# Down product, query projections, first score maxima and second gated feed-forward of a two-layer kernel: work re-ordered and re-assigned between engines

## The diff under test

In the down and query stage the program of each engine is unrolled and put in another order. Each down pair of a batch shares one PSUM bank and is added to `X` by one instruction. The row maxima of batch 0 are made between the down products of batches 4 to 7, in banks 2 and 3. The projection of batch 6 and the transposes and projection of batch 7 are moved into the first body of the attention. The low part of the queries is taken straight from PSUM. Clearing the stacks and the value tile moves from GpSimd to ScalarE, and so does the copy of `sel`, from VectorE. In the second feed-forward ScalarE applies Silu instead of Sigmoid; even inner tiles are multiplied by VectorE out of PSUM, odd ones as before by GpSimd after a copy of up by ScalarE; the input is turned one block at a time inside the loop. The quantisation of h goes in five parts (256, 256, 512, 512, 512 rows) instead of four of 512, the last two of them rounded by ScalarE alone. The last two output products of the attention go to two banks.

```diff
-FIRST_MAXIMA = (2, 0, 2, 0, 2, 10)
+FIRST_MAXIMA = ((0, 0), (0, 0), (0, 0), (0, 0), (0, 2), (2, 2), (2, 2), (2, 4))
...
+X8_AT = ((0, 4), (1, 4))
+H_PARTS = ((0, 256, 3), (256, 512, 3), (512, 1024, 3), (1024, 1536, 0), (1536, 2048, 0))
...
+            sp.wait_ge(s_("k_out"), 64)
+            sp.wait_ge(s_("stacks_clear"), 1)
+            load_keys(0, 0)
+            first_queries(0)
+            for b in range(1, 3):
+                sp.wait_ge(s_("stacks_clear"), b + 1)
+                load_keys(b, b)
+            first_queries(1)
+            first_queries(2)
...
-            pool.wait_ge(s_("oi_used"), B)
-            for z in range(3):
-                pc.step(pool.memset(KS[0:96, z].rearrange("p u e k -> p (u e k)").bitcast(F32), 0.0))
-                pool.sem_inc(s_("stacks_clear"), 1)
-                if z < 2:
...
-            with pool.Fori(0, TC) as c:
-                for k in range(IC):
...
-                    pool.wait_ge(s_("up_ready"), 3 + n + 1)
-                    pool.tensor_tensor(GU[:, k, ds(TW * c, TW)], SA[:, k % 3], SU[:, k % 3], ALU.mult).then_inc(s_("h_ready1"), 1)
+            def odd_products(c):
+                for k in range(1, IC, 2):
+                    pool.wait_ge(s_("silu_ready"), IC * c + k + 1)
+                    pool.wait_ge(s_("up_ready"), 2 + IC // 2 * c + k // 2 + 1)
+                    pool.tensor_tensor(GU[:, k, ds(TW * c, TW)], SA[:, k % 3], SU[:, k // 2], ALU.mult).then_inc(s_("h_odd"), 1)
...
-                query_turn(2 * i + 4, 0, True, True, True)
-            vc.leave(2)
-            def maxima(b, n):
+            def residual(b):
+                dve.wait_ge(s_("d_ps"), b + 1)
+                xb = X[:, 2 * b:2 * b + 2, :].rearrange("p a d -> p (a d)")
+                vc.step(dve.scalar_tensor_tensor(xb, bank(b % 2), col(57), xb, ALU.mult, ALU.add))
+                dve.sem_inc(s_("d_read"), 1)
+                if b < B - 1:
+                    batch_variance("q", b, b % 2)
...
+            def query_low(b):
+                dve.wait_ge(s_("qh_ready"), b + 1)
+                for g in range(DC):
+                    last = dve.scalar_tensor_tensor(KL[:, b, g], bank(7 - b % 2)[:, g * S:g * S + S], bqk[:, 0, g:g + 1], KH[:, b, g], ALU.add, ALU.subtract)
+                last.then_inc(s_("q_parts"), 1)
...
+            for b in range(4):
+                o_parts(b)
+            residual(0)
+            o_parts(4)
+            query_norm(0)
+            residual(1)
+            o_parts(5)
+            query_norm(1)
+            residual(2)
+            o_parts(6)
             vc.step(dve.memset(MN[:, :, :], 0.0))
             dve.sem_inc(s_("sm_free"), 2)
-
-            def first_maxima(i):
-                for n in range(sum(FIRST_MAXIMA[:i]), sum(FIRST_MAXIMA[:i + 1])):
-                    maxima(0, n)
-
-            for b in range(B, B + 3):
-                query_turn(b, b % 2, False, b == B, False)
-                first_maxima(2 * (b - B))
-                query_turn(b, b % 2, False, False, True)
-                first_maxima(2 * (b - B) + 1)
-            dve.wait_ge(s_("q_parts"), B)
+            query_norm(2)
+            query_low(0)
+            residual(3)
+            o_parts(7)
+            for b in range(4, B):
+                first_maxima(b, 0)
+                query_norm(b - 1)
+                query_low(b - 3)
+                residual(b)
+                first_maxima(b, 1)
+            max_parts(0)
+            batch_variance("q", B - 1, 1)
+            query_low(B - 3)
...
+                    if queries and h == 0:
+                        query_norm(B - 1)
+                    if queries and h == 3:
+                        query_low(B - 2)
+                    if queries and h == 9:
+                        query_low(B - 1)
...
-            dve.sem_inc(s_("silu_ready"), 3)
-            dve.sem_inc(s_("up_ready"), 3)
-            dve.sem_inc(s_("h_ready1"), 3)
-            def silu(c, k):
...
-                dve.wait_ge(s_("sg_ready"), n + 1)
-                dve.scalar_tensor_tensor(SA[:, k % 3], bank(2 * (k % 3)), rsx[:, 0, k:k + 1], SG[:, k % 3], ALU.mult, ALU.mult).then_inc(s_("silu_ready"), 1)
...
+            def even_product(c, k):
+
+                dve.wait_ge(s_("silu_ready"), IC * c + k + 1)
+                dve.wait_ge(s_("g8_ps"), 2 * IC * c + 2 * k + 2)
+                dve.scalar_tensor_tensor(GU[:, k, ds(TW * c, TW)], bank(2 * (k % 3) + 1), rsx[:, 1, k:k + 1], SA[:, k % 3], ALU.mult, ALU.mult).then_inc(s_("h_even"), 1)
...
+            def pair(c, k):
+                even_product(c, k)
                 if k >= 2:
                     h_max(c, k - 2)
...
+                    h_max(c, k - 1)
+                elif c > 0:
...
+            def h_part(i):
+
+                at, end, own = H_PARTS[i]
+                if own:
+                    dve.tensor_scalar(HI[:, IC - own:IC, at:end], GU[:, IC - own:IC, at:end], col(51), None, ALU.mult).then_inc(s_("h8_half"), 1)
+                    dve.wait_ge(s_("h8_half"), i + 1)
+                dve.wait_ge(s_("h8_ready"), i + 1)
+                dve.tensor_scalar(HQ[:, :, at:end], HI[:, :, at:end], Q8, -Q8 - 1.0, ALU.min, ALU.max).then_inc(s_("hq_ready"), 1)
...
+            h_part(0)
+            h_part(1)
             vc.step(dve.tensor_scalar(col(52), col(50), tg[:, 3:4], None, ALU.mult))
             dve.wait_ge(s_("rd_ps"), 1)
             vc.step(dve.tensor_scalar(RD[:, :], bank(7)[:, 0:D], col(52), None, ALU.mult))
-            dve.sem_inc(s_("y8_read"), 8)
...
+            dve.sem_inc(s_("rd_read"), 1)
+            h_part(2)
+            y_tiles(0, 2)
+            h_part(3)
+            y_tiles(2, 6)
+            h_part(4)
+            y_tiles(6, NT)
...
-                        last = act.activation(KH[:, ds(b - 3, 1), g, :], src.unsqueeze(1), ACT.Identity, bias=bqk[:, 0, g:g + 1])
-                    last.then_inc(s_("qf_ready"), 1)
...
+            def place_query(b):
+
+                act.wait_ge(s_("qt_ps"), b + 1)
+                cp(QTr[:, b % 2].rearrange("p c d -> p (c d)"), bank(4 + b % 2)).then_inc(s_("qt_sb"), 1)
+
...
+            def clear_stack(z):
+
+                act.activation(KS[0:96, z].rearrange("p u e k -> p (u e k)").bitcast(F32), ones[0:96, 0:1].broadcast_to([96, PAIRS * S]), ACT.Copy, scale=0.0).then_inc(s_("stacks_clear"), 1)
+
+            def place_sel(z):
+
+                act.activation(KS[96:128, z].rearrange("p u e k -> p (u e) k"), sel[96:128].unsqueeze(2).broadcast_to([32, HEADS, S]), ACT.Copy).then_inc(s_("sel_placed"), 1)
...
+                v = VX[:, :].rearrange("p z c h v -> p (z c h) v")[:, :, DK:DK + 1]
+                act.activation(v, ones[:, 0:3 * QT * HEADS].unsqueeze(2), ACT.Copy).then_inc(s_("values_clear"), 1)
+
+            for b in range(B - 1):
+                round_o(b)
+            place_query(0)
+            round_o(B - 1)
+            place_query(1)
+            act.wait_ge(s_("oi_ready"), B)
+            clear_stack(0)
+            query_high(0)
+            clear_stack(1)
+            act.wait_ge(s_("sel_ready"), 1)
+            for b in range(2, B - 1):
+                place_query(b)
+                query_high(b - 1)
+                if b == 2:
+                    clear_stack(2)
+                    clear_values()
+                elif b < 6:
+                    place_sel(b - 3)
+            def place_max(b, slot, half_, at=6):
...
+                    if queries and h == 1:
+                        query_high(B - 2)
+                    if queries and h == 3:
+                        place_query(B - 1)
+                    if queries and h == 6:
+                        query_high(B - 1)
...
-                n = IC * c + k
-                act.wait_ge(s_("g8_ps"), n + 1)
-
...
-                act.activation(SG[:, k % 3], bank(2 * (k % 3)), ACT.Sigmoid, scale=rsx[:, 0, k:k + 1]).then_inc(s_("sg_ready"), 1)
...
-                act.activation(SU[:, k % 3], bank(2 * (k % 3) + 1), ACT.Copy, scale=rsx[:, 1, k:k + 1]).then_inc(s_("up_ready"), 1)
...
+                act.wait_ge(s_("g8_ps"), 2 * IC * c + 2 * k + 1)
+                if k % 2:
+                    act.wait_ge(s_("h_even"), IC // 2 * c + (k + 1) // 2)
+                else:
+                    act.wait_ge(s_("h_odd"), IC // 2 * c + k // 2 + 1)
+                act.activation(SA[:, k % 3], bank(2 * (k % 3)), ACT.Silu, scale=rsx[:, 0, k:k + 1]).then_inc(s_("silu_ready"), 1)
+                if k % 2:
+                    act.wait_ge(s_("g8_ps"), 2 * IC * c + 2 * k + 2)
+                    act.activation(SU[:, k // 2], bank(2 * (k % 3) + 1), ACT.Copy, scale=rsx[:, 1, k:k + 1]).then_inc(s_("up_ready"), 1)
+
+            load_table(ACT.Silu)
...
+            for at, end, other in H_PARTS:
+                act.activation(HI[:, 0:IC - other, at:end], GU[:, 0:IC - other, at:end], ACT.Copy, scale=sc[:, 51:52]).then_inc(s_("h8_ready"), 1)
...
-                for n in range(sum(FIRST_MAXIMA[:i]), sum(FIRST_MAXIMA[:i + 1])):
-                    smax(0, n, 0)
-
```

(133 more changed lines are left out.)

187 lines of the change are left out of this document (65 added, 122 removed).

## The program it belongs to

```python
x = x + tanh(g_ffn[0]) * ffn0(layernorm(x))        # ends in o @ w_down.T, o quantised to 16 bits
x = x + tanh(g_xattn[1]) * attention1(layernorm(x), ctx, ctx, ...)
x = x + tanh(g_ffn[1]) * ffn1(layernorm(x))        # x is 8 x 256 x 256

def attention1(q, k, v, ...):                      # 16 heads of 16
    Q, K, V = proj(q, Wq, bq), proj(k, Wk, bk), proj(v, Wv, bv)
    attn = softmax(einsum('bhqd,bhkd->bhqk', Q, K))
    return einsum('bhqk,bhkd->bhqd', attn, V) @ Wo.T + bo

def ffn1(x):                                       # inner width 704, kept as 768
    xq = fake_quant(x)                             # 8 bits, one scale from max|x|
    h = silu(xq @ Wg.T) * (xq @ Wu.T)
    h = fake_quant(h)                              # one scale from max|h| over all of h
    return h @ Wd.T
```

## Where the time went without the edit

| | |
|---|---|
| time, median of 3 runs | 514.14 us (513.82 to 516.22) |
| the profiled execution's own time | 516.18 us |
| its span | 514.2 us |
| busy in the span: TensorE, VectorE, ScalarE, GpSimd | 406.8, 389.9, 319.4, 170.5 us |
| first down matmul of the first feed-forward | at 222.99 us |
| first exponential of the second attention | at 300.58 us |
| 290 to 300 us: TensorE, VectorE, ScalarE busy; granted clock | 4.99, 7.85, 2.64 us; 0.50 |
| first transposes of the second feed-forward's input | at 442.27 us |
| first gate and up matmul of the second feed-forward | at 444.42 us |
| its overall maximum over the inner maxima | at 487.85 us |
| its first down matmul | at 492.91 us |

### One profiled run, no edit

One profiled execution on the slowest core, in us unless ns is written; L12 is line 12 of the kernel. 1 busy time (PEld: TensorE's weight loads), 2 busy tenths in 40 slices (PEclk: granted clock), 3 DMA queues, 4 the chain that ended last, 5 costly groups with the idle time before them and its releaser, 6 DMA issues.

```text
span 514.2 us, 8291 instructions
## 1 busy us (share of the span) xinstructions
PE 406.8 (79%) x2630; PEld 250.8 (49%) x2630; DVE 389.9 (76%) x765; ACT 319.4 (62%) x489; POOL 170.5 (33%) x149
## 2 busy tenths in 40 slices
PE   2999899399999299269797588999999986558564
PEld 1888788255443034157685134555555543222143
DVE  2689867656879979978986876789888824469984
ACT  3647488767378769573234167787777872359640
POOL 2010399120037875201941700011101000149836
PEclk9999999699999879779999669999999998679879
DMA  6930102240000000000342102102220000000013
GB/s 215 353 87 0 42 1 81 82 141 30 1 2 0 0 1 0 0 1 1 97 134 72 47 0 64 45 23 58 61 61 1 0 1 1 0 0 1 0 42 122
DMA packets 35070, 24.06 MB, mean 47 GB/s; under 512 B 3552, under 2 KB 34400, under 8 KB 34912
## 3 DMA queue, kind: packets, MB, share of 16 engines
q1 hardware_dynamic: 34464, 23.67, 15.4%
q10 hardware_dynamic: 576, 0.00, 0.1%
HBM read 17.37 MB, written 6.29 MB: 46 GB/s over the span
## 4 chain that ended last, share of the span: by engine, by line
PE 44%; DVE 32%; issue 11%; ACT 8%; POOL 2%; DMA 1%; DVEq 1%; POOLq 0%; SPq 0%; ACTq 0%
PE PS L1420 8%; PE PS L1543 5%; DVE GU L811 5%; PE PS L1513 5%; PE PS L1531 4%; PE PS L1564 3%; PE PS L1489 3%; PE PS L1288 3%; PE PS L1316 2%; PE PS L1334 2%; DVE gmx L694 2%; DVE gmx L704 2%; DVE GU L746 2%; DVE GU L699 2%; PE PS L1501 2%
## 5 line engine op out<-in xcount | busy, mean ns | idle before, releaser
L811 DVE TENSOR_REDUCE GU<-PS 128x2 f32<-128x512 f32 x128 | 82.4, 682 | 18.1 <-PE PS L1513 16.6
L1420 PE MATMUL PS<-KQ,W 128*128 128x512 f16 x396 | 91.3, 390 | 4.1 <-ACT GU L1156 2.3
L1216 ACT ACTIVATE GU<-PS 128x512 f32<-128x512 f32 x128 | 73.4, 597 | 24.3 <-PE PS L1531 22.7
L1420 PEld LDWEIGHTS PS<-KQ,W 128*128 128x128 f16 x396 | 38.8, 100 | 52.6 <-issue 5.3
L357 POOL TENSOR_TENSOR brstd<-bvare,half 128x2 f32<-128x2 f32 x16 | 14.1, 884 | 143.9 <-DVE bvare L866 110.1
L1513 PE MATMUL PS<-GU 96*128 96x512 f16 x128 | 50.2, 414 | 12.2 <-DVE GU L811 8.3
L992 ACT ACTIVATE GU<-PS 128x512 f32<-128x512 f32 (+1 forms) x64 | 40.0, 656 | 23.2 <-PE PS L1420 12.8
L1531 PE MATMUL PS<-GU 128*128 128x256 f16 x256 | 49.7, 279 | 1.6 <-ACT GU L1216 1.1
L418 POOL TENSOR_TENSOR GU<-GU 128x1024 int32<-128x1024 int32 x12 | 28.1, 2358 | 32.7 <-DVE GU L699 32.7
L1489 PE MATMUL PS<-W,GU 128*128 128x256 f16 x288 | 33.9, 280 | 4.6 <-DVEq L763 4.6
L464 POOL TENSOR_TENSOR GU<-GU 128x512 f32 x24 | 30.4, 1285 | 19.0 <-DVE GU L937 19.0
(11 more groups left out here) (207 smaller groups left out, 884.4 us busy)
## 6 DMA issues: line engine op xcount, KB each, us to landing
GU<-k_scratch SPq DMA_DIRECT2D x48, 64.0 KB, 2.5
GU<-q_scratch SPq DMA_DIRECT2D x24, 128.0 KB, 2.6
k_scratch<-KQ SPq DMA_DIRECT2D x4, 512.0 KB, 5.4
q_scratch<-KQ SPq DMA_DIRECT2D x32, 64.0 KB, 1.7
out<-H SPq DMA_DIRECT2D x16, 128.0 KB, 1.7
GU<-in_ctx SPq DMA_DIRECT2D x4, 256.0 KB, 3.8
GU<-in_mask_BxS_ik SPq DMA_DIRECT2D x1, 1024.0 KB, 9.5
ui<-in_ctx SPq DMA_DIRECT2D x4, 256.0 KB, 4.9
```

The costliest lines, as they stand in the source:

```text
L811: dve.tensor_reduce(NMX[:, c, 2 * u:2 * u + 2], bank(c).rearrange("p (e k) -> p e k", e=2), AX.X, ALU.max, negate=True).then_inc(s_("sm_fr ...
L1216: act.activation(PT[:, u, e].rearrange("p c q -> p (c q)"), bank(2 + e), ACT.Exp).then_inc(s_("pt_ready"), 1)
L1420: last = mm(out_, W0[:, n, wz, d * 768 + j * P:d * 768 + j * P + P], XT[xz][:, d, TW * c:TW * c + TW], start=(e == 0 and d == 0), stop=(e ...
```

## Timing with the edit

Faster: a run takes 4.7% less time than it did.

The changed kernel takes 490.18 us (median of 4 runs, 487.58 to 494.12) against 514.89 us for the kernel before (4 runs): a ratio of 0.9527, 95% interval 0.9483 to 0.9571, so 24.7 us less. The profiled execution took 494.12 us with a span of 492.3 us; it is the slowest of the four, and that matters when its stages are read. Two of the kernels further down, the one with only the down and query stage changed and the one with late maxima, had one slow execution, over 1.5% above their fastest: it is their profiled one, their medians hold it, and the ratios leave it out.

The account below looks back on a forecast made before the run. It took TensorE's work to bound the stretch before the first exponential and ScalarE, as fullest engine, the feed-forward. 514.1 less 11 (first stage), 10 (feed-forward) and 2.5 (tail and banks) gave about 490.5 us, range 483 to 499.

Parts of the forecast that it names:

- the first stage: First down matmul to first exponential, 77.6 us before: exponential 15 us earlier, about 11 us kept after work moved into attention.
- What passes through TensorE ahead of the first body: Down and query stage: 33.9 downs, 11.3 projections, 4.5 transposes, 8.4 maxima, in all 58.1 us, plus 4.5 for placing.
- The cost in the first body: First attention body, TensorE nearly full: two projections and a transpose moved in cost 4.4 us, so about 11 remain.
- The relief of VectorE: Down and query stage: the change takes the selector copies off VectorE, beside filling down slots with maxima; no separate size.
- The feed-forward: Second, gated feed-forward loop: ScalarE becomes fullest, about 29 us with placements; 32 to 34 us instead of 43.4, gain 10.
- start and end: Gated feed-forward loop: two or three us added to ScalarE's work for the loop's start and end.
- The tail: Behind the gated feed-forward: smaller first parts of h start the down product about 2 us earlier, gaining 2 us.
- The half microsecond for a second bank of the last output: Last output products of the attention: two banks instead of one give half a microsecond.
- The way to the other side: ScalarE's clearing and selector copies delay queries, TensorE waits, feed-forward clock drops: ends at 518 us; chance of slower 0.03.

## Afterwards

### Why the prediction was right, and which of its steps missed

**The total was right: 490.5 predicted, 490.2 measured.** The main cause of the 24.7 us is the down and query stage, with the overlap of the first maxima and the down products as its largest part. With that stage changed and the second feed-forward left as it was, the kernel took 501.94 us against 515.15, 13.2 less. With everything changed but the 16 first maxima put behind the last down product again, it took 499.05 us instead of 490.18, and its stage from the first down matmul to the next feed-forward was 7.2 us longer than the changed kernel's 205.8 (218.0 before). That the total came within 0.3 us is luck: the first stage gained more than forecast, the second feed-forward less, and single executions of the changed kernel spread over 6.5 us.

**What passes through TensorE ahead of the first body.** The step was a sum of 58.1 us of matmuls plus 4.5 for the placing, 62.6 from first down to first exponential. It measured 63.4. Errors of both signs are in it and nearly cancel: the maxima were costed at 522 ns and took 394 on average, 2 us less for 16 of them, while TensorE was not busy all the time, as it waited for the first query stack until 249.70 (2.75 us) and for VectorE's maxima in each late slot (0.6 us). The prediction also said that TensorE stood nearly still in the tail that the change removes. It was busy there for half of the time (4.99 of 10 us) at a granted clock of 0.50, and what filled the tail was VectorE, whose ten maxima took 6.87 us without a gap.

**The cost in the first body.** The last projections, deferred into it, were put at 4.4 us (15 gained, 11 kept). The attention stage grew by 2.0 only, which is why the first stage gained 12.2 and not 11. With these projections put back ahead of the body, 2.0 us came back between the first and the last exponential, and the first exponential came 5.9 us later behind the last down product. The time was 489.38 us all the same: in that execution the last down product ended 3.1 us sooner, as the first stack landed earlier, and the output matmuls at the end of the attention ran at full clock, 2.1 us less. So the deferral pays about 4 us where it acts, in two traces, and a gain that the times can't show.

**The relief of VectorE.** The prediction named taking the selector copies off VectorE beside the overlap. With the three copies back on it the first exponential came 63.3 us after the first down matmul, against 63.4: nothing that shows, as only one down slot grew, by 0.7 us. Where the 5.0 us come from that the overlap doesn't explain is seen behind the last down product, from whose end to the first exponential it took 29.7 us before and 18.8 in the kernel with all first maxima there. Of these 10.9 us the traces put 5.9 down to the deferred projections, and 2.2 to a copy of the maxima that took 2370 ns before, when GpSimd's bias additions ran beside it, and 182 ns after, when those were issued later. Against them stand 2.3 us more for the down products, with the wait for the first stack, and 3.6 more in the attention. The copy and the rest, 2.8 us, were not isolated by a run.

**The feed-forward.** This is the step that missed. The prediction took ScalarE as the fullest engine and let its work set the pace, 26.1 us of activations and copies and about 29 with the placing of the turned blocks, added two or three for start and end, and expected 32 to 34 us for the loop and a gain of 10 (its own terms add up to 31 or 32). ScalarE's activations and copies were indeed 24.2 us, 27.3 with the placing, but the loop took 38.6 us in the profiled execution, a gain of 4.8. The term that was mis-sized is "start and end", 11.3 us in place of two or three. Two things are in it.

The first is the clock. TensorE came to the loop after waits, at a granted clock of 0.50, and its first twelve matmuls took 5.30 us; with extra matmuls that kept it busy until then they took 2.77, and the kernel 486.96 us.

The second is VectorE, the fullest engine, busy for 28.7 us against ScalarE's 25.2 (busy time counts instructions that overlap once, so it is below the 27.3 added up above). Behind the fifth of a block's six tiles it had its product, two maxima and then the quantisation of the next block but one in a row, so that TensorE waited 2.75 and 2.62 us before the third and the fourth block. More than half of each wait is, by an estimate from the trace, GpSimd's doing: the two passes of the quantisation took 0.75 and 0.43 us alone, and 1.23 and 1.42, then 1.73 and 1.43 us beside GpSimd's products, 1.5 and 2.0 us more in all. In some executions the clock fell again behind such a wait (the next 24 matmuls took 7.78 us in the changed kernel's trace and 5.53 in another execution of the same loop). With the third and fourth block quantised and turned earlier one wait went and the loop took 32.0 us, with VectorE busy without a gap through its second half.

The unchanged loop took 38.5, 35.9 and 35.1 us in three other executions, 37.0 on average with the 38.6, so the typical gain is nearer 6.4 than 4.8. By the times the whole second feed-forward brings 0.9718 less 0.9527, 9.8 us, give or take 4, against the 12 that loop and tail were given.

**The tail.** Two us were expected from the smaller first parts of h. The down product did start 2.0 us sooner behind the overall maximum (3.1 us against 5.1), and the stretch from that maximum to the end went from 26.4 to 24.8, 1.6. The half microsecond for a second bank of the last output was not isolated: from the last exponential to the quantisation it took 16.8 us before and 16.6 after.

**What the profile could not tell.** 3.3 of the 21.9 us between the two profiled spans lie ahead of the first down matmul, in work that both share. It came at 223.0 us before, and at 219.7, 219.7, 219.5, 221.6, 220.0, 218.9 and 223.0 in the seven kernels with the same program up to there.

**The way to the other side.** The fear was that ScalarE, with clears and selector copies, would hold up the queries in each slot. It came true once. The first stack came late, behind ScalarE's clearing, the store and the load, and TensorE waited 2.75 us, with its clock at 0.70 in that stretch (248 to 253 us). In the later slots nothing of the kind is seen: ScalarE's three copies took 3.6 us each in a slot of 7.95.

### What to carry to other kernels

- A row of reductions that takes turns with single matmuls costs more than its own time. Here VectorE set its pace (0.69 us each), TensorE's clock fell to 0.50 in it, and the projection behind it took 3.38 us instead of 1.74. Put such pairs between dense blocks of other matmuls as soon as their operands are there; here that was worth 7.2 us in the traces and 6.4, give or take 4, by the times.
- When a loop is costed by its fullest engine, add up every engine, with what GpSimd's work does to VectorE's copies. Then add what the first block pays at the low clock, and look at the order on the other engines where TensorE needs the next block: a preparation that stands behind that block's last work comes late (2.75 and 2.62 us here).
- A local gain can vanish in the time. Work moved out of the serial tail took 5.9 us out of it and cost 2.0 in the loop, and the time didn't show it; taking copies off an engine that was not the last to arrive brought nothing. Compare one stage across several executions before its microseconds are added up.

### What the runs showed of the hardware

VectorE's plain copies and scalings in SBUF took longer when GpSimd multiplied or added beside them. The timeline of the changed kernel (start us, us, engine, line, what, idle before), first with GpSimd running, then without:

```profile
440.59 1.26 POOL L461 TENSOR_TENSOR GU<-GU 128x512 f32<-128x512 f32 x1 [0.46 <-ACT GU L1294]
440.71 1.42 DVE L924 TENSOR_SCALAR ui<-ui 128x1024 f16<-128x1024 int16 x1
```

```profile
428.64 0.43 DVE L924 TENSOR_SCALAR ui<-ui 128x1024 f16<-128x1024 int16 x1
```

The same instruction took 1.42 us and 0.43 us: the first time it ended at 442.13, 0.28 us after GpSimd's. In the kernel before, a copy of 32 elements, which took 0.18 us elsewhere, shows it more strongly:

```profile
291.19 4.63 POOL L452 TENSOR_TENSOR X<-X,BC 128x1024 f32<-128x1024 f32 x2
...
293.49 2.37 DVE L816 CAST GU<-GU 128x32 f16<-128x32 f32 x1
```

VectorE's reductions out of PSUM did not stretch (0.69 us in the same stretch at 292.76). The Trainium skill ("GPSIMD Engine Reference", § 1. Specifications) says that GpSimd shares its SBUF interfaces with VectorE and contends with VectorE's instructions in a 2-port mode or with two SBUF inputs. The traces show the contention for a copy and a scaling with one input each; in which mode these ran no run shows.
